# The transposes for the second channel mix directly behind the state's outer products, in the loop

**Profile.** How to read it: one execution, slowest core, us unless ns; L and a number is a source line. 1 busy time by engine, 2 the same in 40 slices (tenths; PEclk the granted TensorE clock), 3 DMA queues, 4 the chain that set the end, 5 groups by cost and what they waited for, 6 DMA issues and landing times.

```text
span 334.3 us, 11273 instructions
## 1 busy us (share of the span) xinstructions
PE 323.9 (97%) x4252; PEld 303.2 (91%) x4252; DVE 298.0 (89%) x699; ACT 206.4 (62%) x414; POOL 136.5 (41%) x242
## 2 busy tenths in 40 slices
PE   7889999999999999999999999999999999999995
PEld 7679989999899999999999999989999999999893
DVE  4998899999998999899999989999997989888883
ACT  3685665774757586575758657575866738164542
POOL 3476563708153350716345070634516114333320
PEclk9999999999999999999999999999999999999999
DMA  7611010102002010200202020011001000000001
GB/s 243 240 35 33 3 31 3 35 2 64 4 1 65 2 65 4 63 4 3 64 2 64 4 64 2 10 58 34 2 2 34 2 33 4 31 2 33 5 31 63
DMA packets 11556, 12.08 MB, mean 36 GB/s; under 512 B 1008, under 2 KB 11120, under 8 KB 11504
## 3 DMA queue, kind: packets, MB, share of 16 engines
q1 hardware_dynamic: 11072, 11.18, 10.7%
q10 hardware_dynamic: 432, 0.20, 0.2%
HBM read 7.18 MB, written 4.19 MB: 34 GB/s over the span
## 4 chain that ended last, share of the span: by engine, by line
PE 90%; DVE 5%; issue 2%; ACT 0%; POOL 0%; DVEq 0%; ACTq 0%; POOLq 0%
PE psum L1105 39%; PE psum L1097 26%; PE psum L1089 6%; PE psum L1176 5%; PE psum L1208 5%; PE psum L1195 3%; PE psum L1166 2%; PE psum L1221 2%; PE psum L1298 2%; DVE xrT L800 1%; DVE w_lo L175 1%; PE psum L1315 1%; PE psum L1279 1%; DVE dT L780 0%; DVE state_dec L845 0%
## 5 line engine op out<-in xcount | busy, mean ns | idle before, releaser
L234 POOL TENSOR_TENSOR xr_lo<-xrT,xr_hi 128x512 fp32r<-128x512 f32 x27 | 45.4, 1695 | 118.9 <-ACT xr_hi L427 118.9
L396 ACT ACTIVATE xn<-x,shift,rstd 128x256 f32<-128x256 f32 x92 | 49.7, 590 | 2.7 <-POOL shift L323 2.6
L836 DVE TENSOR_TENSOR attn<-psum,decay 128x512 f32<-128x512 f32 x64 | 42.2, 683 | 6.6 <-PE psum L1176 5.9
L466 ACT ACTIVATE kT<-psum 128x512 f32<-128x512 f32 x16 | 9.6, 598 | 51.9 <-PE psum L1097 51.9
L1105 PE MATMUL psum<-w_hi,xr_hi 128*128 128x256 f32 x120 | 37.6, 314 | 0.5 <-issue 0.5
L700 DVE BATCH_NORM_STATS2 stats<-x 128x6 f32<-128x256 f32 x94 | 34.9, 413 | 3.5 <-DMA x<-in_x 3.4
L1097 PE MATMUL psum<-xa_hi,w_hi 128*128 128x256 f32 x128 | 36.4, 284 | 0.4 <-DVE xa_lo L814 0.3
L1097 PE MATMUL psum<-xa_lo,w_hi 128*128 128x256 f32 x128 | 35.6, 278 | 0.0
L1097 PE MATMUL psum<-xa_hi,w_lo 128*128 128x256 f32 x128 | 35.6, 278 | 0.0
L1105 PE MATMUL psum<-w_hi,ka_hi 128*128 128x256 f32 x120 | 35.4, 295 | 0.1
L319 POOL TENSOR_TENSOR rstd<-var_eps,exponent 128x2 f32<-128x2 f32 x47 | 33.4, 710 | 3.7 <-DVE var_eps L711 3.7
(11 more groups left out here) (122 smaller groups left out, 1040.7 us busy)
## 6 DMA issues: line engine op xcount, KB each, us to landing
x<-in_x SPq DMA_DIRECT2D x15, 256.0 KB, 2.9
x_out<-y SPq DMA_DIRECT2D x15, 256.0 KB, 3.0
w_f<-in_w SPq DMA_DIRECT2D x7, 256.0 KB, 6.1
decay<-in_decay SPq DMA_DIRECT2D x1, 512.0 KB, 6.8
decq<-in_decq SPq DMA_DIRECT2D x1, 256.0 KB, 6.5
deck<-in_deck SPq DMA_DIRECT2D x1, 256.0 KB, 6.5
x_out<-y SPq DMA_DIRECT2D x2, 128.0 KB, 1.7
x<-in_x ACTq DMA_DIRECT2D x1, 128.0 KB, 2.8
```

What stands on the lines that cost most here:

```text
L234: engine.tensor_tensor(xr_lo[f][n % 2][:], xrT[f][n % 2][:], xr_hi[f][n % 2][:].bitcast(F32), ALU.subtract).then_inc(xr_lo_ready[f], 1)
L396: act.activation(xn[s][n % 2][:, t, :], x[n % len(x)][:, t, :], ACT.Identity, bias=shift[s][n % 2][:, t:t + 1], scale=rstd[s][n % 2][:, t: ...
L836: dve.tensor_tensor(attn[r][:], bank[B_SCORES[r]].rearrange("p (g c i) -> p g c i", g=G, c=TILES), decay[:, r, :, :].unsqueeze(2).broadcas ...
```

**Old kernel.**

| | before |
|---|---|
| time, median of 3 runs | 336.08 us (335.08 to 336.76) |
| span of the profiled execution | 334.3 us |
| TensorE matmul (PE) busy | 323.9 us (97%) |
| weight load (PEld) busy | 303.2 us (91%) |
| VectorE (DVE) busy | 298.0 us (89%) |
| ScalarE (ACT) busy | 206.4 us (62%) |
| GpSimd (POOL) busy | 136.5 us (41%) |
| chain that ended last | PE 90%, DVE 5%, issue 2% |

**Computes.**

```python
def ffn(x, W_r, W_k, W_v, mu_r, mu_k):
    x_prev = jnp.concatenate([zeros, x[:, :-1, :]], axis=1)
    xr = mu_r * x + (1.0 - mu_r) * x_prev
    xk = mu_k * x + (1.0 - mu_k) * x_prev
    r = jax.nn.sigmoid(jnp.einsum('btc,dc->btd', xr, W_r))
    k_act = jnp.square(jax.nn.relu(jnp.einsum('btc,dc->btd', xk, W_k)))
    return r * jnp.einsum('btc,dc->btd', k_act, W_v)

x = x + 0.5 * ffn(layernorm(x))
x = x + retention(layernorm(x), Wq, Wk, Wv, Wo)   # state decayed and updated by k^T v, chunk by chunk
x = x + 0.5 * ffn(layernorm(x))
```

**Modification.** In the ten steps of TensorE's loop the four transposes of the second channel mix's next block are issued behind `outer`, ahead of the first half of the gate product of the block before it. They stood between the two halves of that gate product. Their semaphore wait moves with them. The other engines' orders and TensorE's order outside the loop stay as they are.

```diff
@@ -1471,10 +1471,10 @@
             for i in range(6, 16):
                 pe.wait_ge(krow_ready, i - 3)
                 outer(i - 4)
+                pe.wait_ge(val_ready, i - 3)
+                transpose_T(FFN2, i - 5)
                 pe.wait_ge(relu_ready[FFN1], i - 1)
                 gate(FFN2, i - 6, 0)
-                pe.wait_ge(val_ready, i - 3)
-                transpose_T(FFN2, i - 5)
                 gate(FFN2, i - 6, 1)
                 pe.wait_ge(attn_ready[1], i - 3)
                 gate(FFN1, i - 2, 0)
```

**Predicted.** The prediction took TensorE to bound the kernel: +0.33 us of stall and -0.09 us of saved turn make about +0.24 us a step, +2.4 us over ten steps, 338.5 us. It expected 338.4 us, range 337.0 to 339.4 us.

**After the run.** The edit cost 0.83% of the run time.

The changed kernel takes 339.20 us (median of four; 338.76 to 339.38), the kernel before, with one run more than above, 336.16 us. The ratio is 1.0083, 95% interval 1.0067 to 1.0099: slower by 3.0 us. The profiled execution has a span of 337.0 us against 334.3.

A forecast was written before the change was run, and what follows sets the result against it.

The forecast's parts named there:

- a new stall of TensorE: Moved transposes in TensorE's loop wait for both xn instructions, beginning at about 162.13 us, 0.31 to 0.34 us late.
- TensorE bounds the loop: TensorE, busy 97% of the span, has no idle time another engine ends; a step's change returns ten times.
- ScalarE would not catch up: ScalarE's normalization stands behind the value product's evacuation, which follows TensorE's value product at a fixed distance.
- The latency from the end of xn to the waiting weight load: Hand-over read at the kernel's start, 0.12 us; puts the transposes at about 162.13 us after xn's end at 162.01.
- The saved turn: Transposes beside the outer products, both fp32, remove one turn between fp32r and fp32: about 0.09 us less a step.
- The other side of the forecast: Normalization ends in time in effect or later slack swallows the stall; only the saved turn stays: 335.2 us, not slower.

**Why the prediction was right.**

It was slower by 3.0 us (339.20 us), where 338.4 us was forecast, within 337.0 to 339.4 us, though only 0.2 us under its upper end, and with 0.72 on slower. The mechanism held. One term of a step's sum was worth less than forecast and one was missing, and the forecast of 0.24 us a step came out as 0.30.

- The main cause is a new stall of TensorE, 0.33 us in each of the ten loop steps. The moved transposes need both halves of xn, the normalized input of the second channel mix, from ScalarE. In the kernel before TensorE did half a gate product (0.82 us) between the outer products and these transposes; ScalarE's xn ended at 162.01 us in a step in which that gate half ran from 161.82 to 162.64 us, so nobody waited. Now the transposes come first and start 0.72 us behind the start of the outer products, where the gate half had started after 0.39 us. Forecast: 0.31 to 0.34 us. The wait put into the kernel before by itself, with nothing moved, makes a step 0.29 us longer (338.30 us, ratio 1.0062). The changed kernel with xn computed earlier by ScalarE has steps of 19.45 us (336.78 us, ratio 1.0015), and with the two transposes of the first tile released by the first xn alone 19.42 us (335.81 us, 0.9991). ScalarE's earlier xn without the change is worth nothing (336.25 us, 0.9997).
- That TensorE bounds the loop, so that a step's stall returns ten times: right. Steps went from 19.40 to 19.70 us, each of them alike, and 10 x 0.30 = 3.0 us is what the medians differ by. No later wait swallowed any of it.
- That ScalarE would not catch up: right. xn stands behind the evacuation of the value product, and in the changed kernel that ran from 161.47 us and xn from 161.97 us, 1.00 and 0.50 us ahead of the outer products at 162.47. Before it was 160.44 and 160.93 against 161.44, the same distances. A stall of TensorE moves ScalarE with it, so a constant lateness stays constant.
- The latency from the end of xn to the waiting weight load, taken as 0.12 us from one place at the start: 0.11 us in the loop. The Trainium skill, "TensorE: Matmul & The Clock Gate", section "Step-by-step: what each phase is for", says that TensorE may pull a weight load ahead of matmuls in flight. This trace agrees: in the kernel before, behind the gate half, the transposes' weight load starts 0.11 us ahead of their matmul (162.53 and 162.64 us), while the last gate matmul runs. Behind the wait it is 0.03 us ahead (163.16 and 163.19). But the wait is not needed for that: with xn early, directly behind the outer products and with no wait, it was 0.00 us ahead.
- The saved turn. The first fp32r matmul behind fp32 work holds the next one for 0.21 us in place of 0.12, and the change puts two pieces of fp32 work side by side, so one such turn goes: forecast at -0.09 us a step. The step that failed is this term. Where it stood alone, with xn early, only 0.02 us was left of it up to the next layer's transposes: 18 gate matmuls in one piece took 2.20 us in place of 2.28, but the transposes directly behind the outer products took 0.41 us in place of 0.35. The whole step was even 0.05 us longer (19.45 against 19.40). In the changed kernel the two come to -0.13 and +0.03 us, which looks like the forecast; but 0.08 of these 0.10 us are there only behind the stall, and so don't belong to the turn. The other side of the forecast, 335.2 us once the stall is hidden, was therefore too low as well: the kernels that hid it, one of them in nine of the ten steps, took 336.78 and 335.81 us beside 336.26 us before.
- The rest of the step, put at nothing without a word, took 0.07 us more, though its order is unchanged.
- So the sum was +0.33 - 0.13 + 0.03 + 0.07 = +0.30 us a step, where +0.33 - 0.09 = +0.24 had been written. Up to the next layer's transposes the forecast of 0.24 us met the measured 0.23, by luck in its second term; all that the sum fell short of is the 0.07 us behind them.

What stays open is this 0.07 us. It is in every kernel whose TensorE order or waits around the outer products differ from before (16.44 to 16.45 us against 16.38), the one with nothing but an added wait included, so it isn't the moved transposes. It isn't the stall of the same step either: where xn was early there was none, and the first step behind the loop, with the same order in all six kernels and no wait for xn, took 20.32 us in these four and 20.27 in the other two. It lies within the 18 matmuls of fp32r that follow the products with the value rows: they take 2.15 us before and 2.22 us in the others, though in the step compared ScalarE and VectorE run the same instructions beside them at distances that agree to 0.02 us. No run tells why. Differences of this kind also come without any change of TensorE's order: further behind the loop the kernel before and the one with xn early in the old order, whose TensorE programs are the same, drift 0.13 us apart within 14 us.

**What to carry to other kernels.**

An instruction moved forward on a full engine needs its producer checked at the new place, not at the old one: take the producer's end plus the hand-over seen in the trace (0.05 to 0.12 us here), subtract the time at which the engine would be free, and take what is left times the steps. Work between two dependent instructions, like the gate half here, may be hiding a latency that no wait in the profile shows, for a wait appears only once the cover is gone. When such a wait is for several parts, start with the part that is ready first: ordering four transposes by tile hid a stall of 0.33 us without touching the producer.

**What the runs showed of the hardware.**

- A stream of fp32r matmuls of 256 columns runs at two distances, about 0.114 and 0.118 us, in stretches that come back in every step at the same places. The 18 gate matmuls took 2.15 us in the two kernels whose transposes ahead of them were held by xn (the changed one and the one by tile), and 2.20 us where nothing held them. With the wait alone added, the gate half behind the outer products took 0.79 and 0.81 us by turns, against 0.82. So a part of a stall, 0.01 to 0.06 us here, is won back right behind it. That this is what came before, and not something else that differs, is read from four kernels and is not proved.
- Transposes directly behind the 16 outer products (32 matmuls in the trace) took 0.41 us to the next matmul without any wait, and 0.35 us behind fp32r matmuls of 256 columns. The difference lies between the first transpose and the second, which start 0.16 us apart in place of 0.11. Adjacent fp32 work was no cheaper than fp32 work set in between.
- From the end of xn to the weight load that waited for it took 0.11 us for the first of four transposes, 0.05 us for the gate's, and 0.05 us again for the third transpose in the kernel that waits by tile. So it isn't the kind of load that decides, and a single latency read from one place was good to 0.06 us, no better.
